# Attention and expert layers on one core: one piece of columns is loaded earlier, and three loads of rows are cut into 120 and 5 partitions

## The chip, the cores and the metric

The kernel runs on one core of a Trainium2 chip. The metric is the device time of one execution in microseconds. The kernel before took 200.63 us (median of 3 runs, 200.6 to 201.04). One further execution was profiled, and it took 200.79 us.

## The reference

Eight items (batch entries) of 56 tokens of width 256 go through a cross-attention block and then a mixture of eight experts. `ctx` holds 1500 context rows per item, used both as keys and as values. The shapes are `x` (8, 56, 256) and `ctx` (8, 1500, 256), all float32; the masks are all false.

```python
xn = layernorm(x)
q, k_new, v_new = xn @ wq.T, xn @ wk.T, xn @ wv.T
k = concat([ctx, k_new], axis=1)          # 1556 keys per item
v = concat([ctx, v_new], axis=1)
x = x + (softmax(q @ k.T / 16) @ v) @ wo.T
...
w = top_p_weights(softmax(xn2 @ router_w.T), 0.9)
for e in range(8):
    out = out + (silu(xn2 @ gate_w[e].T) * (xn2 @ up_w[e].T)) @ down_w[e].T * w[:, e:e+1]
x = x + out
```

## The kernel before, in words

The attention works on pairs of items (0 and 1, 2 and 3, 4 and 5, 6 and 7), one pair per pass of a loop of four passes. The host stores the context twice. `ctx_t` has it turned, so that a channel is a partition: an item is three parts of *columns*, each 128 partitions by 1000 floats, and the scores `q @ k.T` read them. `ctx_n` has it as *rows*, 12 chunks of 125 context rows: an item is again three parts, each of four chunks and 1024 floats wide, padded with zeros on the host from 125 to 128 partitions. The weighted sum of the values (`weighted_sum`, L1059) reads partitions 0 to 124 of them.

All loads stand in one program on the sync engine (SP), in an order written by hand, and go to one queue. Columns of item b go to slot b modulo 3 of `ring`, rows to slot b modulo 4 of `rows`. A load into a slot that is in use waits on SP: `load_columns` for the scores of the pair that had the slot (`score_ps`), `load_rows` for that pair's weighted sum (`pv_ps`). Everything behind the waiting load waits with it. Rows 0.0 means part 0 of the rows of item 0, and so on; the "fourth item" is item 3.

TensorE works in a fixed order. In pass n it computes the scores of pair n, then the weighted sum of pair n - 1. The first part of the scores of pair 1 is pulled forward into pass 0, behind the first transposes of `probs`: it needs columns 2.0 and 3.0. The weighted sum of the last pair stands behind the loop in three calls, the last of which needs rows 6.2 and 7.2. The experts follow, with their weights as the next items of the same queue (`first` and further items of `ring`).

A load counts 16 on its own semaphore when it has landed. `rows_arrived` gives the count that a reader of rows waits for; slots 0 to 3 have a semaphore for each part.

Of the kernel before, what the change touches and what calls it, by code (L numbers as in the profile page):

```python
# [28 lines left out]
P = 128  # L29
# [7 lines left out]
CP = KV // CH  # L37
SB = 3
# [7 lines left out]
CCOLS = (2 * KD + KD) * P  # L46
WCOLS = IC * CCOLS
TSLOTS, NSLOTS = 3, 4
HT = TOK // 2
EARLY, LATE, ALL = slice(0, HT), slice(HT, TOK), slice(0, TOK)  # L50
STEPS = [(u, EARLY) for u in range(IC)] + [(u, LATE) for u in range(IC)] + [(u, ALL) for u in range(IC, UNITS)]
# [12 lines left out]
def build(nc, xw, wproj, rw, ctx_t, ctx_n, wffn, out):  # L64
    with ExitStack() as ctx:
        def sb(name, shape, dt=F32):
            return ctx.enter_context(nc.sbuf_tensor(name, shape, dt))
# [4 lines left out]
        def sem(name):  # L72
            return ctx.enter_context(nc.semaphore(name))
# [10 lines left out]
        def gate_bank(s):  # L84
            if s < HALVES:
                return score_col[s % SB][:, 0:HT]
            if s == HALVES:
# [3 lines left out]
        def up_bank(s):  # L91
            if s < HALVES:
                return score_col[s % SB][:, HT:TOK]
            return up_full[s % 2][:, 0:TOK]
# [21 lines left out]
        rows = [sb(f"rows{i}", [P, CH * D]) for i in range(NSLOTS)]  # L116
# [74 lines left out]
        rows_in = [[sem(f"rows_in{i}_{part}") for part in range(SB)] for i in range(NSLOTS)]  # L191
# [33 lines left out]
        def ring_parts(item):  # L225


            if item < B:
                return [slice(j * KD * SC, (j + 1) * KD * SC) for j in range(SB)]
            return slice(0, WCOLS // 2), slice(WCOLS // 2, WCOLS)  # L230
# [4 lines left out]
        def ring_item(e):  # L235

            return B + e - 1
# [23 lines left out]

        def rows_arrived(eng, b, part):

            eng.wait_ge(rows_in[b % NSLOTS][part], 16 * (b // NSLOTS + 1))

        def queries(ap):

# [10 lines left out]
        @block.sync  # L278
        def _(sp):

            sp.dma_start(front[:, :], xw).then_inc(front_in, 16)

            def load_ring(item, src, part):
                c = ring_parts(item)[part]
                sp.dma_start(ring[item % TSLOTS][:, c], src[:, c]).then_inc(ring_in[item % TSLOTS][part], 16)

            def load_columns(b, part):
                if b >= TSLOTS:

                    sp.wait_ge(score_ps, SB * ((b - TSLOTS) // 2 + 1))  # L290
                load_ring(b, ctx_t[b], part)

            def load_rows(b, part):
                if b >= NSLOTS:

                    sp.wait_ge(pv_ps, (b - NSLOTS) // 2 + 1)
                c = slice(part * GC * D, (part + 1) * GC * D)
                sp.dma_start(rows[b % NSLOTS][:, c], ctx_n[b, :, c]).then_inc(rows_in[b % NSLOTS][part], 16)  # L298

            def load_weight_rows(e):  # L300
                one = w32T[e:e + 1, :].rearrange("r (a t) -> r a t", a=1).broadcast_to([1, P, TOK])
                sp.dma_start(wbs[e], one).then_inc(wb_in[e - 2], 16)

            def load_first(piece):

                c = (slice(0, 2 * CCOLS), slice(2 * CCOLS, 3 * CCOLS), slice(3 * CCOLS, WCOLS))[piece]
                sp.dma_start(first[:, c], wffn[0][:, c]).then_inc(first_in[piece], 16)

            def load_expert(e, part):
                item = ring_item(e)  # L310
                if e <= TSLOTS:
                    sp.wait_ge(score_ps, SB * ((item - TSLOTS) // 2 + 1))
                else:

                    sp.wait_ge(whi_done, IC * (e - TSLOTS + 1))
                    sp.wait_ge(wlo_done, IC * (e - TSLOTS + 1))
                load_ring(item, wffn[e], part)


            for part in range(SB):  # L320
                for b in (0, 1):
                    load_columns(b, part)

            sp.dma_start(wkv[:, :, :, :], wproj[:, 0:2]).then_inc(wp_in, 16)
            for part in range(SB):
                load_columns(2, part)
            load_rows(0, 0)
            load_rows(1, 0)
            load_rows(0, 1)
            for part in range(SB):  # L330
                load_columns(3, part)
            sp.dma_start(wo[:, :, :], wproj[:, 2]).then_inc(wo_in, 16)
            sp.dma_start(rws[:, :, :], rw).then_inc(rw_in, 16)
            for b, part in ((1, 1), (0, 2), (1, 2)):
                load_rows(b, part)

            for b in (4, 5):
                for part in range(SB):
                    load_columns(b, part)
            for part in range(SB):  # L340
                for b in (2, 3):
                    load_rows(b, part)
            for part in range(SB):
                for b in (6, 7):
                    load_columns(b, part)
            for part in range(SB):
                for b in (4, 5):
                    load_rows(b, part)
            for part in range(SB):
                for b in (6, 7):  # L350
                    load_rows(b, part)
                if part == 0:
                    load_first(0)
            load_first(1)
            load_first(2)
            load_expert(1, 0)
            load_expert(1, 1)
            for e in range(2, TSLOTS + 1):
                for part in range(2):
                    load_expert(e, part)  # L360
            sp.wait_ge(w32T_ready, 1)
            for e in range(2, E):
                load_weight_rows(e)
                if e + TSLOTS - 1 < E:
                    for part in range(2):
                        load_expert(e + TSLOTS - 1, part)
            sp.wait_ge(fin_ready, 2)
            sp.dma_start(out_v[:, 0:2, :], fin[0:PT, 0:2, :]).then_inc(out_done, 16)
            sp.wait_ge(fin_ready, 4)
            sp.dma_start(out_v[:, 3, :], fin[0:PT, 3, :]).then_inc(out_done, 16)  # L370
            sp.wait_ge(out_done, 3 * 16)
# [25 lines left out]
        def _(act):  # L397
# [7 lines left out]
            for h in range(2):  # L405
                c = slice(h * HT, (h + 1) * HT)
                for k in range(KD):
                    act.wait_ge(xT_ps, 2 * h + k + 1)
                    act.copy(xT[:, k, c], xT_banks[h][k][:, c]).then_inc(xT_act, 1)
            for h in range(2):  # L410
                c = slice(h * HT, (h + 1) * HT)
                for m in range(KD):
# [429 lines left out]
        def _(pe):  # L842
# [24 lines left out]
            def project_queries(h):  # L867

                c = slice(h * HT, (h + 1) * HT)
                for m in range(KD):  # L870
# [178 lines left out]
            def weighted_sum(o, j):  # L1049


                pe.wait_ge(*((pt_dve, 2 * o + 1) if j % 2 else (pt_act, 2 * o + j // 2 + 1)))
                rows_arrived(pe, 2 * o, j)
                rows_arrived(pe, 2 * o + 1, j)
                if o == 0 and j == 0:
                    pe.wait_ge(v_act, 1)
                for c in range(GC * j, GC * (j + 1)):
                    for h in range(2):
                        mm(ob[h * HALF:h * HALF + SQ, 0:D], probsT[0:CP, c * PT + h * SQ:c * PT + (h + 1) * SQ],  # L1059
                           rows[(2 * o + h) % NSLOTS][0:CP, c * D:(c + 1) * D], start=c == 0, stop=False,  # L1060
                           tile_position=(0, h * HALF), skip_group_check=True)
# [174 lines left out]
```

## Time and profile before

| | |
|---|---|
| median of 3 runs | 200.63 us (200.6 to 201.04) |
| the profiled execution's own time | 200.79 us |
| its span in the trace | 199.0 us |
| TensorE matmul busy | 194.6 us, 98% of the span |
| TensorE weight load, VectorE, ScalarE busy | 161.0, 133.8, 92.6 us |
| DMA | 41.09 MB |

The span runs from the first to the last instruction that the profiler saw; the 1.8 us between it and the execution's own time lie around it. A stretch of TensorE is best judged by the distance between the starts of its groups, since the ends of matmuls are modelled and a short wait can hide in a busy time. In the timeline x48 counts matmul passes: an f32 matmul of the program stands there as two.

### The profile page before, as it was taken

The page shows a single profiled execution, that of the slowest core. Times are in us where ns is not written, and L with a number is a line of the kernel's source. Part 1 is how long each engine was busy: PE and PEld are TensorE (multiplying, and loading weights), DVE is VectorE, ACT ScalarE, POOL GpSimd, SP SyncE. Part 2 cuts the span into 40 slices and gives each one's busy share as a digit, 9 for nine tenths or more (in the row PEclk, how much of TensorE's full clock was granted, in tenths as well). Part 3 has the DMA queues.
Part 4 walks back from the last instruction along what each step waited for, and adds up shares of the span by engine and source line. Part 5 has one row for each costly group of instructions (what it writes and reads, how often), then busy time and mean ns, then how long its engine had stood idle before and what let it go on. Part 6 is the DMA issues. An engine that isn't in the chain of part 4 may idle for free.

```text
span 199.0 us, 3339 instructions
## 1 busy us (share of the span) xinstructions
PE 194.6 (98%) x1194; PEld 161.0 (81%) x1194; DVE 133.8 (67%) x297; ACT 92.6 (47%) x194; POOL 1.7 (1%) x11
## 2 busy tenths in 40 slices
PE   8999999999999999999999999999999999999993
PEld 7846846546556759999999999999999999999993
DVE  0577352346548687696878867887877878878743
ACT  2315546306306675494545534535436345364440
POOL 3000000000000000000000000000000000000000
PEclk9999999999999999999999999999999999999998
DMA  6999999999999999601888692069189860000003
GB/s 230 380 415 409 403 406 407 408 407 410 404 409 415 407 414 416 263 0 7 27 237 134 173 185 12 3 246 112 8 282 77 27 27 0 0 3 0 0 3 92
DMA packets 11312, 41.09 MB, mean 206 GB/s; under 512 B 1376, under 2 KB 2592, under 8 KB 11296
## 3 DMA queue, kind: packets, MB, share of 16 engines
q1 hardware_dynamic: 11168, 40.76, 66.1%
q8 instruction: 10, 0.16, 0.3%
q10 hardware_dynamic: 128, 0.11, 0.2%
q14 instruction: 6, 0.05, 0.1%
HBM read 39.03 MB, written 0.46 MB: 198 GB/s over the span
## 4 chain that ended last, share of the span: by engine, by line
PE 86%; DMA 8%; SPq 3%; DVE 1%; issue 0%; POOL 0%; POOLq 0%
PE scores L946 30%; PE ptb L984 18%; PE ob L946 8%; DMA rows<-ctx_n 8%; PE scores L1082 8%; PE ob L1059 6%; SPq L298 2%; PE tail L854 2%; PE ptb L846 2%; PE mb L864 1%; PE mb L1045 1%; PE ob L911 1%; PE ptb L875 1%; DVE rows L839 1%; PE mb L911 1%; PE ob L901 1%
## 5 line engine op out<-in xcount | busy, mean ns | idle before, releaser
L490 ACT CAST hhi<-rows 128x448 fp32r<-128x448 f32 (+1 forms) x33 | 18.3, 555 | 49.9 <-DVE rows L771 48.0
L776 DVE TENSOR_TENSOR hlo<-rows,hhi 128x448 fp32r<-128x448 f32 (+1 forms) x33 | 20.1, 611 | 16.5 <-ACT hhi L490 16.2
L946 PE MATMUL scores<-x2hi,whi 128*128 128x448 f32 (+1 forms) x114 | 29.6, 341 | 0.0
L946 PE MATMUL scores<-x2hi,wlo 128*128 128x448 f32 (+1 forms) x114 | 29.3, 338 | 0.0
L946 PE MATMUL scores<-x2lo,whi 128*128 128x448 f32 (+1 forms) x114 | 29.2, 337 | 0.0
L662 DVE TENSOR_TENSOR wlo<-ring,whi 128x768 fp32r<-128x768 f32 x28 | 26.8, 958 | 2.2
L403 ACT CAST whi<-ring 128x768 fp32r<-128x768 f32 x28 | 23.2, 830 | 0.0
L1059 PE MATMUL ob<-rows,probsT 125*56 125x256 f32 x192 | 22.0, 381 | 0.2 <-DMA rows<-ctx_n 0.2
L984 PE MATMUL ptb<-hhi,whi 128*128 128x448 f32 x60 | 21.8, 363 | 0.0
L984 PE MATMUL ptb<-hhi,wlo 128*128 128x448 f32 x60 | 21.7, 362 | 0.0
L984 PE MATMUL ptb<-hlo,whi 128*128 128x448 f32 x60 | 21.6, 360 | 0.0
L1082 PE MATMUL scores<-ring,qT 128*64 128x500 f32 x96 | 21.4, 588 | 0.0
L946 PEld LDWEIGHTS scores<-x2lo,whi 128*128 128x128 f32 x114 | 20.2, 189 | 1.2
L946 PEld LDWEIGHTS scores<-x2hi,wlo 128*128 128x128 f32 x114 | 20.2, 189 | 1.0
L946 PEld LDWEIGHTS scores<-x2hi,whi 128*128 128x128 f32 x114 | 20.1, 189 | 1.0
L771 DVE TENSOR_TENSOR rows<-rows 128x448 f32<-128x448 f32 (+1 forms) x33 | 19.9, 609 | 0.8
L483 ACT ACTIVATE rows<-scores 128x448 f32<-128x448 f32 (+1 forms) x35 | 17.3, 497 | 5.9 <-PE scores L946 5.9
L1059 PEld LDWEIGHTS ob<-rows,probsT 125*56 125x56 f32 x192 | 12.9, 130 | 7.4 <-issue 1.1
L760 DVE TENSOR_TENSOR rows<-rows,scores 128x448 f32<-128x448 f32 (+1 forms) x22 | 11.6, 536 | 5.6 <-PE scores L946 4.5
L457 ACT ACTIVATE probs<-scores,nm,sq 128x500 f32<-128x500 f32 x12 | 9.1, 763 | 13.0 <-DVE nm L728 13.0
L1082 PEld LDWEIGHTS scores<-ring,qT 128*64 128x64 f32 x96 | 6.4, 137 | 10.8 <-issue 10.4
L701 DVE TENSOR_REDUCE mx<-scores 128x1 f32<-128x500 f32 x12 | 8.1, 678 | 7.7 <-PE scores L1082 7.7
(207 smaller groups left out, 256.6 us busy)
## 6 DMA issues: line engine op xcount, KB each, us to landing
rows<-ctx_n SPq DMA_DIRECT2D x24, 512.0 KB, 12.7
ring<-ctx_t SPq DMA_DIRECT2D x24, 500.0 KB, 8.2
ring<-wffn SPq DMA_DIRECT2D x14, 768.0 KB, 12.5
rows<-w32T SPq DMA_DIRECT2D x6, 224.0 KB, 11.2
front<-xw SPq DMA_DIRECT2D x1, 768.0 KB, 4.4
first<-wffn SPq DMA_DIRECT2D x1, 768.0 KB, 15.6
first<-wffn SPq DMA_DIRECT2D x2, 384.0 KB, 15.7
wkv<-wproj SPq DMA_DIRECT2D x1, 512.0 KB, 10.3
```

The costliest lines, as they stand in the source:

```text
L403: act.copy(whi[u // IC % 2][:, chunk_cols(u)], packed(u)).then_inc(whi_done, 1)
L457: act.activation(probs[:, j * SC:(j + 1) * SC], score_bank(j), ACT.Exp, bias=nm[:, n:n + 1], scale=sq[:, n:n + 1], accum_out=rs[:, 4 * n + ...
L483: act.activation(sil[s % 2][:, STEPS[s][1]], gate_bank(s), ACT.Silu).then_inc(silu_done, 1)
L490: act.copy(hhi[u % 2][:, t], hid[u % 2][:, t]).then_inc(hhi_done, 1)
L662: dve.tensor_tensor(wlo[u // IC % 2][:, chunk_cols(u)], packed(u), whi[u // IC % 2][:, chunk_cols(u)].bitcast(F32), ALU.subtract).then_inc ...
L760: dve.tensor_tensor(sw[u % SWS][:, t], sil[s % 2][:, t], up_bank(s), ALU.mult).then_inc(sw_done, 1)
L771: dve.tensor_tensor(hid[u % 2][:, t], sw[u % SWS][:, t], wbs[e][:, t], ALU.mult).then_inc(hid_done, 1)
L776: dve.tensor_tensor(hlo[u % 2][:, t], hid[u % 2][:, t], hhi[u % 2][:, t].bitcast(F32), ALU.subtract).then_inc(hlo_done, 1)
L946: ins = mm(dst, w[k], xx[:, k, t], start=n == 0, stop=n == 3 * KD - 1)
L984: ins = mm(y_ps[m], w[m], h[u % 2][:, :], start=u == 0 and i == 0, stop=u == UNITS - 3 and i == 2, skip_group_check=True)
L1059: mm(ob[h * HALF:h * HALF + SQ, 0:D], probsT[0:CP, c * PT + h * SQ:c * PT + (h + 1) * SQ], rows[(2 * o + h) % NSLOTS][0:CP, c * D:(c + 1) ...
L1082: ins = mm(scores[h * HALF:(h + 1) * HALF, j * BANK:j * BANK + SC], qT[:, k, n * PT + h * SQ:n * PT + h * SQ + HALF], ring[(2 * n + h) % T ...
```

## The change

Columns 3.0 are issued directly behind rows 0.0, ahead of rows 1.0; columns 3.1 and 3.2 follow rows 1.0; rows 0.1 go behind the two small weights `wo` and `rws`. Rows 0.0, 2.0 and 4.0 are loaded in two transfers each, partitions 0 to 119 and 120 to 124, where one of 128 partitions stood, and their readers wait for both. All other loads keep their 128 partitions, and no other engine's program changes.

```diff
+MOST = 120
+IN_TWO = ((0, 0), (2, 0), (4, 0))
...
         def rows_arrived(eng, b, part):
 
-            eng.wait_ge(rows_in[b % NSLOTS][part], 16 * (b // NSLOTS + 1))
+            transfers = sum(1 + ((i, part) in IN_TWO) for i in range(b % NSLOTS, b + 1, NSLOTS))
+            eng.wait_ge(rows_in[b % NSLOTS][part], 16 * transfers)
...
                 c = slice(part * GC * D, (part + 1) * GC * D)
-                sp.dma_start(rows[b % NSLOTS][:, c], ctx_n[b, :, c]).then_inc(rows_in[b % NSLOTS][part], 16)
+                for p in (slice(0, MOST), slice(MOST, CP)) if (b, part) in IN_TWO else (slice(0, P),):
+                    sp.dma_start(rows[b % NSLOTS][p, c], ctx_n[b, p, c]).then_inc(rows_in[b % NSLOTS][part], 16)
...
             load_rows(0, 0)
+            load_columns(3, 0)
             load_rows(1, 0)
-            load_rows(0, 1)
-            for part in range(SB):
-                load_columns(3, part)
+            load_columns(3, 1)
+            load_columns(3, 2)
             sp.dma_start(wo[:, :, :], wproj[:, 2]).then_inc(wo_in, 16)
             sp.dma_start(rws[:, :, :], rw).then_inc(rw_in, 16)
-            for b, part in ((1, 1), (0, 2), (1, 2)):
+            for b, part in ((0, 1), (1, 1), (0, 2), (1, 2)):
                 load_rows(b, part)
```

On SP, the loads from columns 2 (`ring2`) to the last rows of the first pair stand so before. Columns 3 go to `ring0`, and the first of them carries the wait for `score_ps`, the scores of pair 0:

```order
9 L285 DMA ring2<-ctx_t 128x1000 x3
10 L298 DMA rows0<-ctx_n 128x1024
11 L298 DMA rows1<-ctx_n 128x1024
12 L298 DMA rows0<-ctx_n 128x1024
13 L285 DMA ring0<-ctx_t 128x1000 [waits score_ps] x3
14 L332 DMA wo<-wproj 128x512
15 L333 DMA rws<-router 128x16
16 L298 DMA rows1<-ctx_n 128x1024
17 L298 DMA rows0<-ctx_n 128x1024
18 L298 DMA rows1<-ctx_n 128x1024
```

and so now:

```order
9 L288 DMA ring2<-ctx_t 128x1000 x3
10 L302 DMA rows0<-ctx_n 120x1024
11 L302 DMA rows0<-ctx_n 5x1024
12 L288 DMA ring0<-ctx_t 128x1000 [waits score_ps]
13 L302 DMA rows1<-ctx_n 128x1024
14 L288 DMA ring0<-ctx_t 128x1000 [waits score_ps] x2
15 L336 DMA wo<-wproj 128x512
16 L337 DMA rws<-router 128x16
17 L302 DMA rows0<-ctx_n 128x1024
18 L302 DMA rows1<-ctx_n 128x1024
19 L302 DMA rows0<-ctx_n 128x1024
20 L302 DMA rows1<-ctx_n 128x1024
```

The wait for the scores of pair 0 has moved ahead of two loads of rows, which until now were issued before it. From rows 1.1 on (row 16 before, row 18 now) the order is the old one.

Further down on SP, the rows of items 4 to 7 and the first expert's weights, before (items 4 and 5 use `rows0` and `rows1`, items 6 and 7 `rows2` and `rows3`):

```order
33 L298 DMA rows0<-ctx_n 128x1024 [waits pv_ps]
34 L298 DMA rows1<-ctx_n 128x1024 [waits pv_ps]
35 L298 DMA rows0<-ctx_n 128x1024 [waits pv_ps]
36 L298 DMA rows1<-ctx_n 128x1024 [waits pv_ps]
37 L298 DMA rows0<-ctx_n 128x1024 [waits pv_ps]
38 L298 DMA rows1<-ctx_n 128x1024 [waits pv_ps]
39 L298 DMA rows2<-ctx_n 128x1024 [waits pv_ps]
```

and now:

```order
36 L302 DMA rows0<-ctx_n 120x1024 [waits pv_ps]
37 L302 DMA rows0<-ctx_n 5x1024
38 L302 DMA rows1<-ctx_n 128x1024 [waits pv_ps]
39 L302 DMA rows0<-ctx_n 128x1024 [waits pv_ps]
40 L302 DMA rows1<-ctx_n 128x1024 [waits pv_ps]
```

Here one issue has become two, and nothing has changed its place.

## Rows read from the trace of the kernel before

**Rows 1.** The page: busy times, granted clock, DMA, in 40 slices

```profile
span 199.0 us, 3339 instructions
PE 194.6 (98%) x1194; PEld 161.0 (81%) x1194; DVE 133.8 (67%) x297; ACT 92.6 (47%) x194; POOL 1.7 (1%) x11
...
PEclk9999999999999999999999999999999999999998
DMA  6999999999999999601888692069189860000003
GB/s 230 380 415 409 403 406 407 408 407 410 404 409 415 407 414 416 263 0 7 27 237 134 173 185 12 3 246 112 8 282 77 27 27 0 0 3 0 0 3 92
```

**Rows 2.** Timeline of PE: start, us, what (count), idle before and releaser

```profile
44.41 5.35 PE L1059 MATMUL ob<-rows,probsT 125*56 125x256 f32 x48
49.59 0.60 PE L1069 MATMUL ob<-vn,probsT 112*56 112x256 f32 x4
...
58.87 5.46 PE L1059 MATMUL ob<-rows,probsT 125*56 125x256 f32 x48
64.13 0.63 PE L1069 MATMUL ob<-vn,probsT 112*56 112x256 f32 x4
...
69.86 1.94 PE L1059 MATMUL ob<-rows,probsT 125*56 125x256 f32 x16
71.95 1.94 PE L1059 MATMUL ob<-rows,probsT 125*56 125x256 f32 x16 [0.15 <-DMA rows<-ctx_n]
73.69 0.63 PE L1069 MATMUL ob<-vn,probsT 112*56 112x256 f32 x4
```

**Rows 3.** Chain that ended last: start, us, what

```profile
55.86 15.95 DMA rows<-ctx_n
71.81 0.14 issue
71.95 1.94 PE ob L1059 x16
```

**Rows 4.** Windows: length, busy by engine, clock, DMA share, GB/s

```profile
0.00:5.00 5.00, 4.01 (x18) 3.92 (x18) 0.00 (x0) 1.28 (x1) 1.66 (x11) 1.00 0.61 228
5.00:17.49 12.49, 12.45 (x66) 7.60 (x66) 8.48 (x29) 4.55 (x13) 0.00 (x0) 1.00 1.01 400
17.49:18.50 1.01, 1.01 (x6) 0.93 (x7) 1.01 (x2) 0.00 (x0) 0.00 (x0) 1.00 1.04 413
18.50:50.24 31.74, 31.73 (x243) 19.08 (x242) 13.37 (x42) 13.87 (x39) 0.00 (x0) 1.00 1.03 407
50.24:60.00 9.76, 9.76 (x71) 5.50 (x73) 5.11 (x14) 2.23 (x7) 0.00 (x0) 1.00 1.02 406
60.00:68.00 8.00, 8.00 (x73) 5.57 (x71) 6.13 (x30) 5.15 (x15) 0.00 (x0) 1.00 1.03 413
```

**Rows 5.** Timeline of SP: start, us, what (count)

```profile
7.03 1.63 SPq L298 DMA_DIRECT2D rows<-ctx_n  x3
17.49 1.28 SPq L285 DMA_DIRECT2D ring<-ctx_t  x3
```

**Rows 6.** DMA issues alone in 7.0:7.1, 8.2:8.3, 17.45:17.5: KB, us to landing

```profile
rows<-ctx_n SPq DMA_DIRECT2D x1, 512.0 KB, 12.9
...
rows<-ctx_n SPq DMA_DIRECT2D x1, 512.0 KB, 14.2
...
ring<-ctx_t SPq DMA_DIRECT2D x1, 500.0 KB, 6.3
```

**Rows 7.** Windows around the issue of a load at 129.85

```profile
129.85:130.80 0.95, 0.95 (x6) 0.89 (x6) 0.92 (x2) 0.00 (x0) 0.00 (x0) 1.00 0.00 0
130.80:130.90 0.10, 0.10 (x3) 0.09 (x2) 0.10 (x1) 0.00 (x0) 0.00 (x0) 1.00 0.63 184
```

**Rows 8.** Timeline of PE, first scores of pair 1

```profile
23.39 0.59 PE L846 MATMUL ptb<-ident,probs 120*125 120x120 f32 x4
23.92 1.90 PE L1082 MATMUL scores<-ring,qT 128*64 128x500 f32 x8
```

**Rows 9.** The page: DMA issues by kind

```profile
rows<-ctx_n SPq DMA_DIRECT2D x24, 512.0 KB, 12.7
...
rows<-w32T SPq DMA_DIRECT2D x6, 224.0 KB, 11.2
```

## The prediction

> **What bounds the kernel now.** I read the page first, then the timeline of PE, the chain, and last the windows and the issues of the loads. The page says that matmuls fill 98% of the span at full granted clock, and that loads move a steady 400 to 416 GB/s over the first 40% of it [rows 1]. So two things run at their limit side by side until about 80 us, and the question is which one waits for the other. A busy time can hide a wait, so I compare starts. The weighted sum of a pair takes 49.59 - 44.41 = 5.18 us when nothing is late; for pair 2 it takes 64.13 - 58.87 = 5.26 us, 0.08 more. In the last pair a third of it takes 73.69 - 71.95 = 1.74 us undisturbed, but from 69.86 to 71.95 it is 2.09 us, 0.35 more [rows 2]. The chain confirms it: its one long piece that isn't TensorE is the load issued at 55.86 (rows 7.2), which lands at 71.81; TensorE starts 0.14 us later [rows 3]. From there the experts run without a visible wait on a load.
>
> So TensorE loses 0.08 + 0.35 = **0.43 us** in all to late rows. That is the most that any order of loads can return here: 0.21% of 200.79. And since TensorE stands waiting at 71.95, the end of the kernel hangs on one number, when rows 7.2 land. A delay of x there costs x; an advance pays at most 0.43.
>
> **When do they land?** With KB of 1024 bytes the loads up to and including rows 7.2 are: front 0.79, 24 columns 12.29, wkv 0.52, wo and rws 0.27, 24 rows 12.58, the first piece of `first` 0.79, together 27.24 MB. Up to 68.00 the windows add up to 5.00 x 228 + 12.49 x 400 + 1.01 x 413 + 31.74 x 407 + 9.76 x 406 + 8.00 x 413 = 26.74 MB [rows 4]. The missing 0.5 MB take 1.2 us, so the average of the 16 DMA engines would be through at 69.2. The landing is at 71.81. A load has landed when its slowest engine is through, so the slowest engine is some 2.6 us behind the average (less whatever a landing itself takes, which I can't separate). The same sum at the third load of rows: 7.49 MB were issued up to it, 6.14 were moved at 17.49, the remaining 1.35 take 3.3 us, so average 20.8; it landed at 8.2 + 14.2 = 22.4, 1.6 us behind [rows 4 to 6]. The kernel's stall is made by one late engine, not by bandwidth.
>
> **The change part by part.**
>
> *Columns 3.0 earlier.* The first scores of pair 1 start at 23.92, and columns 3.0 land at 17.49 + 6.3 = 23.8 [rows 6, 8]. They were just in time. They now come two loads earlier, about 2 x 1.28 us (512 KB at 410 GB/s). TensorE didn't wait measurably, and even had it waited 0.1 us, that would only have shortened its wait at 71.95. Worth 0.00.
>
> *The wait on SP stands ahead of rows 1.0 and 0.1.* SP can't issue columns 3.0 before 17.49 [rows 5]. Before, 1.35 MB were still queued then. Now 1.05 MB less were issued, so 0.30 MB, 0.7 us of work, are left. A new load needs about 0.95 us from its issue until data flows: at 129.85 to 130.80 nothing moves, then it does [rows 7]. So the average DMA engine runs dry for 0.95 - 0.7 = 0.25 us. The slowest one doesn't: rows 0.0 land at 7.0 + 12.9 = 19.9 [rows 6], more than a microsecond after data flow again at 18.45. Engines that are ahead lose some of their lead, which nobody waits for. I take 0.00; the bounds are 0 and 0.95 us (an engine that was ahead here becomes the last one later). Behind this point the next load that SP holds back, at 50.24, has over ten loads ahead of it (rows 7.2, issued 5.6 us later, land after 16), so no second dry spell.
>
> *Rows 0.1 later.* They are used in the middle of the first weighted sum, beyond 30 us, and land about four loads later than 22.4, near 27.5. Hidden by the scores of pair 1.
>
> *Two transfers of 120 and 5.* SP pays three more issues of about 0.43 us (1.28 / 3 [rows 5]). The first falls ahead of a long wait, the other two where over 10 us of loads are queued: 0.00. If that cover were gone they would cost 1.3 us. Bytes: 3 of 128 partitions drop out three times, 37 KB, 0.1 us of the average. What matters is how rows are dealt to engines. An even deal of 128 is 8 per engine; 4096 bytes at 410 / 16 GB/s are 0.16 us. No load in this trace has another number of partitions coming from memory, so this is bounded. If 120 are dealt as 8 to each of 15 engines, and 5 as one to each of 5, then the 16th is spared 3 x 8 x 0.16 = 3.8 us, five engines get 3 x 0.16 = 0.48 us more, and ten are untouched. The low bound is the whole stall back, -0.43; the high bound is dealing to few engines: with 8 engines a load of 120 gives 15 each, 3 x 7 x 0.16 = +3.4 us. I take the deal over 15 as nearest to an even one, and the untouched engines as the likeliest home of the slowest: 0.00. The Trainium skill (DMA: Bandwidth & Descriptors, section on why a DMA increments its semaphore by 16) has a copy run on the largest number of engines up to 16 that divides the partitions, the lowest-numbered ones, so 15 and 5. By that rule the sum stays as it is; the trace can't show it.
>
> **Sum:** 0.00 + 0.00 + 0.00 + 0.00 on 200.79, the profiled execution. It stands 0.16 above the median, so the forecast for the median is 200.6.
>
> **The rivals.**
> 1. *No engine that matters is touched* (forecast): 10 of 16 engines are neither spared nor loaded. 200.6 us, own range 200.4 to 200.9.
> 2. *Faster: the slowest engine is the spared one.* It leads by 1.2 us at the end, and the next slowest decides. If that is 0.43 us earlier, all of the stall goes: 200.2. For it: one engine is clearly late [rows 3, 4], and it was late already at 22.4. Against it: a chance of one in 16 if engines are alike, and a ceiling of 0.43. The skill's same page (Latency and other measured facts) names engines 7 and 15 as usually slower, which would raise that to one in two; no row here names the engine.
> 3. *Slower: the slowest engine is among the five that get a ninth row.* +0.48 us on rows 7.2, 201.1. Chance 5 in 16 if alike. It decides from the point where the extra on the last engine passes 0.40 us.
> 4. *Slower: two engines meet at one part of SBUF.* When all engines read one partition (`w32T`), 224 KB took 11.2 us to land, and the page shows 27 GB/s [rows 1, 9], about what one engine alone moves (410 / 16 = 25.6). So a part of SBUF serves about one engine. If the deal of 120 sends two engines to the same part at once, a late engine takes up to twice the time for its 8 rows: 3 x 1.28 = +3.8, or 2.6 for the two loads behind the dry spell: 203.2 to 204.4. Partial overlap gives 201.5 and up. The 8-engine deal (204.0) ends in the same place. Against it: every part still takes no more rows than before. The skill's page SBUF — State Buffer (The DMA port swizzle) gives 16 ports of eight partitions in two groups of four, 32 apart; eight neighbouring partitions then touch two ports. The 27 GB/s agree with one port's share.
> 5. *Slower: the dry spell reaches the last engine.* +0.25 to +0.95, 200.9 to 201.6.
>
> **How the numbers follow.** Chances: forecast 0.50, rival 2 0.14, rival 3 0.16 (less than 5 in 16, because a lead of the second slowest also has to vanish elsewhere), rival 4 0.13, rival 5 0.07. About 0.2% (0.4 us) is what a measurement can tell from no change. Rival 2's 0.43 is at that edge, and I count most of it, 0.12, as faster. Slower: rivals 3 and 4 and a little of 5, 0.30. The rest, 0.58, is no change. The range starts at 200.2, where the stall is gone, and ends at 201.9, which leaves out the larger part of rival 4, about 1 in 10; the likeliest case's own range is 200.4 to 200.9.
>
> **What the profile after would show.** If right: TensorE's distance from 69.86 to the next third still near 2.0 us, rows 7.2 landing within 0.3 us of 71.8, SP's columns 3.0 still at 17.5, a dip in GB/s between 18.0 and 18.5 and nowhere else, and columns 3.0 landing near 21 to 22. Rival 2: no DMA wait ahead of the last third, and that third starting at 71.6. Rivals 3 and 5: the same wait, 0.2 to 1 us longer. Rival 4: GB/s below 400 where rows 2.0 and 4.0 pass (about 40 and 55 us), and waits already in the weighted sum of pair 1. I am wrong if the slowest engine isn't a fixed one but changes from run to run, since then the shift is a mixture of these cases, or if TensorE's own work moves, which nothing in the change touches.

## The result and the profile after

The changed kernel took 206.47 us (median of 4 runs, 206.1 to 206.74) against 200.75 us for the kernel before beside it. The ratio is 1.0281, with a 95% interval of 1.0268 to 1.0294: 5.7 us slower, outside the range of the prediction. The span of the profiled execution is 204.3 us, 5.3 us longer than before.

The page after, its lines on the clock and the DMA in 40 slices:

```profile
span 204.3 us, 3342 instructions
...
PEclk9999999999999999999999999999999999999999
DMA  6999999999999999920589596039459870000003
GB/s 232 396 414 301 398 409 407 314 346 406 384 276 410 412 411 416 405 87 2 19 40 320 45 307 23 3 94 246 17 164 179 27 26 7 0 3 0 0 3 90
```

The clock is as before. Three dips have appeared in the GB/s, in the 4th, the 8th and 9th and the 12th slice, where [rows 1] had 409, 408 and 407, and 409. The digits above them still say that the DMA engines were busy. Windows on the three places show it sharply (length, busy time by engine with counts, granted clock, DMA share, GB/s). After:

```profile
17.00:20.50 3.50, 3.49 (x24) 3.08 (x26) 1.90 (x3) 0.53 (x1) 0.00 (x0) 1.00 1.03 250
20.50:38.00 17.50, 17.22 (x140) 10.85 (x140) 6.55 (x18) 9.75 (x27) 0.00 (x0) 1.00 1.03 405
38.00:43.00 5.00, 4.88 (x22) 1.62 (x24) 1.75 (x3) 0.37 (x2) 0.00 (x0) 1.00 1.04 257
43.00:55.00 12.00, 10.61 (x89) 7.07 (x87) 5.46 (x23) 4.57 (x14) 0.00 (x0) 1.00 1.02 406
55.00:61.00 6.00, 4.96 (x24) 1.43 (x20) 2.04 (x4) 0.21 (x1) 0.00 (x0) 1.00 1.03 270
```

and the same three of before:

```profile
17.00:20.50 3.50, 3.50 (x21) 2.94 (x18) 1.95 (x4) 0.53 (x1) 0.00 (x0) 1.00 1.03 410
...
38.00:43.00 5.00, 5.00 (x26) 1.64 (x24) 1.99 (x5) 0.85 (x3) 0.00 (x0) 1.00 1.02 406
...
55.00:61.00 6.00, 6.00 (x50) 3.35 (x48) 3.31 (x13) 1.67 (x5) 0.00 (x0) 1.00 1.03 410
```

The DMA share is 1.02 to 1.04 in every row, so the engines weren't short of work. They were as busy as before and moved 250 to 270 GB/s in place of 406 to 410. The bytes not moved (each row's fall in GB/s times its length) are 3.5 x 160 + 5 x 149 + 6 x 140 = 560 + 745 + 840 KB, together 2.1 MB; at 408 GB/s that is 1.4 + 1.8 + 2.1 = **5.3 us**, the whole difference of the spans. The stretches begin about when rows 0.0, 2.0 and 4.0 come up in the queue, and between them the rate is the old one.

The single packets of the trace say how many engines this was. Between 56 and 58 us, the middle one of the packets of 4096 bytes took 161 ns before and 294 ns after, and the shortest one after took 226 ns. So in that stretch no engine wrote a row at its old pace.

The page also counts packets. Before, and after:

```profile
DMA packets 11312, 41.09 MB, mean 206 GB/s; under 512 B 1376, under 2 KB 2592, under 8 KB 11296
DMA packets 11315, 41.05 MB, mean 201 GB/s; under 512 B 1388, under 2 KB 2604, under 8 KB 11299
```

Of the small packets, 128 are the rows of `rws`, 64 bytes each. The other 1376 - 128 = 1248 are 78 x 16, and 78 is the number of transfers that the page lists: one small packet for each engine that takes part. Three loads in two transfers each add 12 small packets, 4 per load, which fits 15 + 5 engines in place of 16.

The timeline of PE shows where that lands (start, us, what, idle before and releaser):

```profile
44.56 0.45 PE L1117 MATMUL tail<-kT,qT 128*64 128x56 f32 x8
45.14 1.94 PE L1063 MATMUL ob<-rows,probsT 125*56 125x256 f32 x16
47.70 1.94 PE L1063 MATMUL ob<-rows,probsT 125*56 125x256 f32 x16 [0.62 <-DMA rows<-ctx_n]
50.27 1.94 PE L1063 MATMUL ob<-rows,probsT 125*56 125x256 f32 x16 [0.63 <-DMA rows<-ctx_n]
52.02 0.63 PE L1073 MATMUL ob<-vn,probsT 112*56 112x256 f32 x4
...
54.58 3.57 PE L1086 MATMUL scores<-ring,qT 128*64 128x500 f32 x16
59.20 1.90 PE L1086 MATMUL scores<-ring,qT 128*64 128x500 f32 x8 [1.04 <-issue]
...
75.16 1.94 PE L1063 MATMUL ob<-rows,probsT 125*56 125x256 f32 x16
77.26 1.94 PE L1063 MATMUL ob<-rows,probsT 125*56 125x256 f32 x16 [0.15 <-DMA rows<-ctx_n]
79.00 0.63 PE L1073 MATMUL ob<-vn,probsT 112*56 112x256 f32 x4
```

The weighted sum of pair 1 took 5.18 us before [rows 2]; from 45.14 to 52.02 it takes 6.88. Its thirds are 2.56 us apart, twice 1.28, since each third needs one load for each of two items and now goes at the pace of the loads. Two thirds of the scores of pair 3 start at 54.58, and the last third waits until 59.20. The profile names no releaser there, but the last columns of pair 3, issued at 45.6, land 13.5 us later, at 59.1. The last wait, which decided before, is the same size: 77.26 - 75.16 = 2.10 us against 2.09. The chain after has the load that ends it (start, us, what):

```profile
61.22 15.90 DMA rows<-ctx_n
77.12 0.14 issue
```

Rows 7.2 land at 77.12, 5.31 us later than in [rows 3]. This is the one number on which the end hangs, as the prediction said.

### The profile page after: what moved, and what is told of

The parts are those of the page before. It is cut to its first block, busy times and chain, and to the rows that moved or that the text cites. A ratio compares the mean times of both kernels' runs of the same rounds, so it can differ in the third digit from the quotient of the medians.

```text
span 204.3 us, 3342 instructions
## 1 busy us (share of the span) xinstructions
PE 195.8 (96%) x1194; PEld 161.6 (79%) x1194; DVE 133.7 (65%) x297; ACT 92.6 (45%) x194; POOL 1.7 (1%) x11
## 4 chain that ended last, share of the span: by engine, by line
PE 75%; DMA 16%; SPq 6%; DVE 1%; issue 1%; POOL 0%; POOLq 0%
PE scores L950 29%; PE ptb L988 18%; DMA rows<-ctx_n 16%; PE ob L950 8%; PE scores L1086 5%; SPq L302 5%; PE tail L858 2%; PE ob L1063 2%; PE ptb L850 1%; PE ob L915 1%; PE ptb L879 1%; DVE rows L843 1%; PE mb L915 1%; PE ob L905 1%; PE mb L868 1%
## 5 line engine op out<-in xcount | busy, mean ns | idle before, releaser
L1063 PE MATMUL ob<-rows,probsT 125*56 125x256 f32 x192 | 22.8, 382 | 2.8 <-DMA rows<-ctx_n 2.6
L1086 PE MATMUL scores<-ring,qT 128*64 128x500 f32 x96 | 22.1, 590 | 1.4 <-issue 1.3
L1063 PEld LDWEIGHTS ob<-rows,probsT 125*56 125x56 f32 x192 | 13.7, 130 | 10.1 <-issue 5.2
```

The lines of the kernel that those rows point to most:

```text
L1086: ins = mm(scores[h * HALF:(h + 1) * HALF, j * BANK:j * BANK + SC], qT[:, k, n * PT + h * SQ:n * PT + h * SQ + HALF], ring[(2 * n + h) % T ...
```

## The experiments

All changes are to the kernel before, unless it is said. In the expectations, theory A is that the loads of 120 partitions send two DMA engines to one part of SBUF, and each then moves half as fast. Beside the runs, the kernel before had medians of 200.74 to 200.86 us.

**1. The new order alone** (the changed kernel without the cut).

```diff
-IN_TWO = ((0, 0), (2, 0), (4, 0))
+IN_TWO = ()
```

> The new order of the loads, with every load of rows in one transfer of 128 partitions. Theory A (two DMA engines meet at one part of SBUF while a load of 120 partitions passes, and each then moves half as fast): the order costs nothing, 200.4 to 200.9 us, and no stretch below 380 GB/s up to 80 us except a dip of a few tenths of a microsecond near 18. Theory B (the wait on SP, now ahead of two loads, runs the queue dry): most of the 5.7 us stays, 203 or more, with a gap in GB/s after 17.5.

200.85 us against 200.80, ratio 1.0004 (0.9995 to 1.0014). The order costs nothing. The small dip is there (windows, columns as above):

```profile
17.50:18.00 0.50, 0.50 (x4) 0.47 (x3) 0.50 (x2) 0.00 (x0) 0.00 (x0) 1.00 1.28 417
18.00:18.50 0.50, 0.50 (x5) 0.46 (x4) 0.17 (x1) 0.21 (x1) 0.00 (x0) 1.00 0.94 260
18.50:19.00 0.50, 0.50 (x4) 0.47 (x3) 0.00 (x0) 0.33 (x1) 0.00 (x0) 1.00 0.76 272
19.00:19.50 0.50, 0.50 (x5) 0.46 (x4) 0.00 (x0) 0.00 (x0) 0.00 (x0) 1.00 1.00 400
```

It misses 0.14 MB, 0.34 us of the average engine, where the prediction had 0.25. It looks different from the three dips, as the DMA share falls to 0.76. And the end doesn't feel it (timeline of PE):

```profile
69.47 1.94 PE L1063 MATMUL ob<-rows,probsT 125*56 125x256 f32 x16
71.58 1.94 PE L1063 MATMUL ob<-rows,probsT 125*56 125x256 f32 x16 [0.17 <-DMA rows<-ctx_n]
```

**2. The cut alone** (the changed kernel with the old order of loads).

```diff
             load_rows(0, 0)
-            load_columns(3, 0)
             load_rows(1, 0)
-            load_columns(3, 1)
-            load_columns(3, 2)
+            load_rows(0, 1)
+            for part in range(SB):
+                load_columns(3, part)
...
-            for b, part in ((0, 1), (1, 1), (0, 2), (1, 2)):
+            for b, part in ((1, 1), (0, 2), (1, 2)):
```

> The old order, with rows 0.0, 2.0 and 4.0 in transfers of 120 and 5 partitions. Theory A: the whole loss, 205.5 to 206.8 us, with three stretches at 210 to 330 GB/s. Theory B: 200.6 to 201. Theory C (the deal alone: five engines get a ninth row): 201.1.

206.12 us against 200.80, ratio 1.0266 (1.0252 to 1.0280), and the three stretches are there, at 269, 260 and 265 GB/s. The cut carries the loss.

**3. One load cut.** The changed kernel with the old order of loads, as in experiment 2, and only rows 4.0 in two transfers.

```diff
-IN_TWO = ((0, 0), (2, 0), (4, 0))
+IN_TWO = ((4, 0),)
```

> The old order, with only rows 4.0 cut into 120 and 5 partitions. Theory A with a cost that does not depend on the place: a third of the loss, 202.5 us. Theory A with a cost that grows with how far the engines are apart (some 2.8 us here against 1.8 us at rows 0.0): 202.3 to 202.8, one slow stretch of about 4 to 5 us near 53 to 58. Theory C: 200.8.

203.10 us, ratio 1.0112 (1.0097 to 1.0127): 2.3 us for one load of 512 KB. That is more than a third of 5.3. If the three costs add up, they are not equal, as the three stretches of 1.4, 1.8 and 2.1 us above aren't either.

**4. Two even halves.** Again the old order and rows 4.0 alone, now as two loads of 64 partitions, which can be dealt evenly over 16 engines. The diff is against the changed kernel.

```diff
-MOST = 120
+MOST = 64
...
-                for p in (slice(0, MOST), slice(MOST, CP)) if (b, part) in IN_TWO else (slice(0, P),):
+                for p in (slice(0, MOST), slice(MOST, P)) if (b, part) in IN_TWO else (slice(0, P),):
```

> The old order, with only rows 4.0 cut, into partitions 0 to 63 and 64 to 127: every engine gets four rows of each, eight in all as before. Theory A: each half reaches only half of the parts of SBUF, so two engines meet at each, and it costs 1.3 us or more (202 to 202.8) although the deal is even; GB/s near 210 to 300 for some 3 to 5 us. Theory C (the uneven deal is what costs): within 0.2 us of the kernel before, GB/s unchanged.

Three executions took 203.02, 203.05 and 203.47 us, and their ratio is 1.0118 (1.0102 to 1.0133), 2.4 us. A fourth, the profiled one, took 501.52 us and is left out; its cause is open. The profile below is of one further execution, of 203.56 us.

> The same kernel as halves_40, for a profile of it at its usual time. Theory A (two engines at one part of SBUF): one stretch near 53 to 58 us at 210 to 300 GB/s with the DMA engines busy all the time, and TensorE's waits begin behind it. Theory C (uneven deal): GB/s near 405 throughout, which its 203.26 us speaks against already.

```profile
50.00:52.00 2.00, 2.00 (x20) 1.78 (x17) 1.10 (x3) 0.71 (x2) 0.00 (x0) 1.00 1.08 407
52.00:54.00 2.00, 2.00 (x13) 0.74 (x13) 0.89 (x4) 0.85 (x3) 0.00 (x0) 1.00 1.01 226
54.00:56.00 2.00, 1.79 (x10) 0.38 (x6) 0.83 (x2) 0.00 (x0) 0.00 (x0) 1.00 1.02 239
56.00:58.00 2.00, 1.36 (x8) 0.57 (x8) 0.52 (x1) 0.00 (x0) 0.00 (x0) 1.00 1.04 313
58.00:60.00 2.00, 2.00 (x22) 1.39 (x18) 0.92 (x3) 0.39 (x2) 0.00 (x0) 1.00 1.01 397
```

The same picture: engines busy, little over half the rate, for about five microseconds. The page counts the packets:

```profile
DMA packets 11328, 41.09 MB, mean 204 GB/s; under 512 B 1392, under 2 KB 2608, under 8 KB 11312
```

1392 is 16 more than before, so each of the two halves ran on all 16 engines. An even deal costs as much.

**5. Two transfers of all 128 partitions**, half the columns each, for rows 4.0 in the old order.

```diff
+IN_TWO = ((4, 0),)
...
-                sp.dma_start(rows[b % NSLOTS][:, c], ctx_n[b, :, c]).then_inc(rows_in[b % NSLOTS][part], 16)
+                mid = (part * GC + GC // 2) * D
+                for c in (slice(c.start, mid), slice(mid, c.stop)) if (b, part) in IN_TWO else (c,):
+                    sp.dma_start(rows[b % NSLOTS][:, c], ctx_n[b, :, c]).then_inc(rows_in[b % NSLOTS][part], 16)
```

> The old order; rows 4.0 come in two transfers of all 128 partitions, two chunks each. As a control for two transfers in the place of one (another issue, another landing): theory A says it costs nothing, 200.6 to 201.0 us and no slow stretch. Theory D (any second transfer costs, by its issue and landing): 202 to 203.

200.84 us against 200.86, ratio 1.0001 (0.9992 to 1.0011). The GB/s stay at 399 to 412 between 50 and 60 us. A second transfer is free here; its issue and its landing hide.

**6. Only the 120.** Rows 4.0 in the old order without their last five partitions: the kernel leaves out these context rows, and its result is wrong. The diff is against the kernel of experiment 3.

```diff
-                for p in (slice(0, MOST), slice(MOST, CP)) if (b, part) in IN_TWO else (slice(0, P),):
+                for p in (slice(0, MOST),) if (b, part) in IN_TWO else (slice(0, P),):
```

> The old order; rows 4.0 come in one transfer of 120 partitions, and the last five are left out (they keep the rows of item 0, so five of 125 context rows of each chunk in this part are wrong). Theory A: the 120 carry the loss, at least 1.6 of the 2.3 us, 202.4 to 203.1. Theory E (the five rows do it, four of which lie next to each other): at most 201.1.

203.10 us against 200.86, ratio 1.0113 (1.0098 to 1.0128). The loss stays, 2.2 us of 2.3, although fewer bytes move.

```profile
DMA packets 11303, 41.06 MB, mean 204 GB/s; under 512 B 1375, under 2 KB 2591, under 8 KB 11287
```

1375 is one less than before, so the 120 partitions ran on 15 engines; eight rows fewer and one small packet fewer are the 9 packets that are missing in all.

**7. Five rows more.** One more load behind rows 4.0, of five partitions into a tile that nothing reads.

```diff
+                if (b, part) == (4, 0):
+                    sp.dma_start(spare[120:CP, :], ctx_n[b, 120:CP, c]).then_inc(spare_in, 16)
...
+            sp.wait_ge(spare_in, 16)
```

> The old kernel with one more transfer of five partitions (120 to 124) behind rows 4.0, into a tile that nothing reads. Theory A: four of the five rows go to one part of SBUF, one after the other, at most 0.6 us, so 200.7 to 201.4. Theory E (the five rows carry the loss): 202.5 to 203.1.

201.24 us against 200.86, ratio 1.0018 (1.0008 to 1.0027): 0.4 us, for 20 KB. Behind a whole load the five cost something; behind the 120 it doesn't show, as experiments 3 and 6 both took 203.10 us.

**8 and 9. The same 64 rows to two places.** One more load behind rows 4.0, into a spare tile. Bytes, rows in memory and number of partitions are equal; only the partitions written differ. Each kernel has one of the two lines.

```diff
+                if (b, part) == (4, 0):
+                    sp.dma_start(spare[0:64, :], ctx_n[b, 0:64, c]).then_inc(spare_in, 16)    # low
+                    sp.dma_start(spare[32:96, :], ctx_n[b, 0:64, c]).then_inc(spare_in, 16)   # middle
...
+            sp.wait_ge(spare_in, 16)
```

> The old kernel with one more load behind rows 4.0, 64 rows of the context into partitions 0 to 63 of a tile that nothing reads. Its 262 KB alone are 0.64 us of the queue. Theory A (two engines at one part of SBUF): 0.64 us and 0.7 us or more beside it, as the four rows of each of 16 engines meet at half of the parts: 202.1 to 203.3 us, with a stretch below 300 GB/s. Theory F (the memory side, or a load of any number of partitions but 128, is slow): the same as spare_middle.

203.09 us against 200.74, ratio 1.0118 (1.0104 to 1.0132).

> As spare_low, the same 64 rows of the context, but into partitions 32 to 95 of the spare tile. If a part of SBUF holds partitions p to p+3 and p+32 to p+35 (p below 32, or from 64 to 95), these 64 partitions lie four in each of 16 parts, and theory A says only the 0.64 us of its bytes: 201.3 to 201.6 us, GB/s above 390 throughout. Theory F: the same as spare_low, 202.1 or more.

201.38 us, ratio 1.0031 (1.0020 to 1.0043). Partitions 32 to 95 cost 0.64 us, what their 262 KB take at 410 GB/s; partitions 0 to 63 cost 2.35. The windows of low, and then of middle:

```profile
52.00:54.00 2.00, 2.00 (x14) 1.07 (x15) 1.41 (x4) 1.03 (x4) 0.00 (x0) 1.00 1.08 355
54.00:56.00 2.00, 2.00 (x12) 0.71 (x10) 0.68 (x1) 0.00 (x0) 0.00 (x0) 1.00 1.01 270
56.00:58.00 2.00, 2.00 (x11) 0.50 (x7) 0.68 (x1) 0.00 (x0) 0.00 (x0) 1.00 1.01 289
```

```profile
52.00:54.00 2.00, 2.00 (x11) 0.71 (x12) 0.79 (x3) 0.58 (x3) 0.00 (x0) 1.00 1.01 398
54.00:56.00 2.00, 2.00 (x12) 0.71 (x10) 1.00 (x2) 0.00 (x0) 0.00 (x0) 1.00 1.03 410
56.00:58.00 2.00, 2.00 (x14) 1.01 (x11) 1.00 (x3) 0.00 (x0) 0.00 (x0) 1.00 1.03 410
```

In the packets between 56 and 58 us, the shortest ones of 4096 bytes took 159 ns in both. Of those of low, 60% took over 200 ns; of those of middle, none did.

This pair shows where the loss is made. Nothing on the memory's side differs, so it comes from the partitions that are written. That engines meet at one part of SBUF is what fits it. That the 120 partitions, which reach every part, lose in the same way, because their rows fall to other engines than the rows of a load of 128, is argued from it and from the same picture in the windows; no run shows the engine that writes a row.

**10. 112 and 13 partitions.** Rows 4.0 in the old order. The diff is against the kernel of experiment 3.

```diff
-MOST = 120
+MOST = 112
```

> The old order; rows 4.0 come as 112 and 13 partitions. Seven rows for each of 16 engines is an even deal, but seven neighbours do not match the groups of four. Theory A: again 1.5 to 2.6 us, 202.3 to 203.4. Theory G (the loss comes from using 15 engines instead of 16): 200.8 to 201.2.

203.03 us against 200.74, ratio 1.0112 (1.0099 to 1.0126). The page counts 1389 small packets, 13 more than before, which is 16 engines for the 112 and 13 for the rest. So it isn't the use of 15 engines either.

**11. A try for a faster version**: let rows 7.2 land before the first weights.

```diff
                     load_rows(b, part)
-                if part == 0:
-                    load_first(0)
+            load_first(0)
             load_first(1)
```

> A try for a faster version: the old kernel with the first expert's first piece (768 KB, 1.9 us of the queue) behind rows 7.2 in place of ahead of rows 6.1. TensorE's wait for rows 7.2 (0.35 us) should go: 200.4 us. Against it: the piece lands at about 71.8 in place of 66.7, and the splits of the first weights on ScalarE and VectorE then start some 4 us later, with VectorE's work for the last pair's tokens behind them; if that chain is late, 201 to 203 us.

206.21 us against 200.74, ratio 1.0291 (1.0266 to 1.0317). It failed, and the loss is beyond what was expected. The wait for rows 7.2 did go (two thirds of the weighted sum in one piece, 70.47 to 73.96, 3.49 us or twice 1.745), but then (timeline of PE):

```profile
70.47 3.67 PE L1058 MATMUL ob<-rows,probsT 125*56 125x256 f32 x32
73.96 0.60 PE L1068 MATMUL ob<-vn,probsT 112*56 112x256 f32 x4
78.03 0.64 PE L845 MATMUL tail<-ident,xn 112*128 112x112 f32 x2 [3.46 <-DVE xn L599]
```

VectorE's split of the late weights stands ahead of the next layer norm in its program (they land at 71.74, and the split ends at 74.5), and TensorE idles 3.46 us. Around the end of that idle time the granted clock is lower (windows):

```profile
76.00:78.00 2.00, 0.00 (x0) 0.00 (x0) 1.72 (x10) 1.99 (x4) 0.00 (x0) 0.95 1.01 415
78.00:80.00 2.00, 1.97 (x10) 1.97 (x11) 2.00 (x3) 1.05 (x3) 0.00 (x0) 0.50 1.02 418
80.00:84.00 4.00, 4.00 (x33) 4.00 (x32) 2.04 (x8) 1.48 (x4) 0.00 (x0) 0.85 0.72 295
```

It is 0.50, 1.2 GHz, for all of 78 to 80 and part of the next window, at most (1 - 0.50) x 2 + (1 - 0.85) x 4 = 1.6 us of work. The starts give it more closely. The transposes of that layer norm start at 78.03, 3.78 us later than in the kernel before (74.25), and those of the one after it at 85.76 against 80.61, 5.15 us later. So 3.8 us are the wait and what was late ahead of it, and 1.4 us the clock, together the 5.1 us by which the span grew (204.1 against 199.0). No version here beats the kernel before.

## Why the prediction was wrong, step by step

**What bounds the kernel** held as far as it was tested. The end followed the landing of rows 7.2 one for one, 5.31 us later with a span 5.3 us longer. That no order could gain more than 0.43 us was not tested, as no order here gained anything. "One late engine" was too simple: the 16 increments that count the landing of rows 7.2 came from 69.02 to 71.81 us before, 69.96 on average, and the last but one 0.6 us ahead of the last.

**Columns 3.0 earlier, worth 0.00:** right. They landed at 17.01 + 4.9 = 21.9, as forecast, and nothing was gained by it. **The wait on SP ahead of two loads, 0.00:** right (experiment 1), its dry spell 0.34 us against 0.25. **Rows 0.1 later:** hidden, as said.

**"Two transfers of 120 and 5 ... I take the deal over 15 as nearest to an even one, and the untouched engines as the likeliest home of the slowest: 0.00":** this step failed. It measured +5.3 us (206.12 against 200.80, experiment 2). The deal itself was right, and the packets of the changed kernel fit it: 15 + 5 engines. But the prediction counted rows per engine and asked which engine was last, and the count hardly matters: an even deal of 64 and 64 costs about the same for one load, 2.4 us against 2.3. No engine stood untouched either. The 16 increments of rows 7.2 came from 71.92 to 77.12 us after, so even the first of them was 2.9 us later. The high bound of the step, +3.4 us for a deal over 8 engines, was also too low, because it too was a count.

**Rival 4** had the mechanism, with a chance of 0.13 and 2.6 to 3.8 us, and both of its signs came: GB/s far below 400 where rows 2.0 and 4.0 pass (257 and 270), and waits of 0.62 and 0.63 us in the weighted sum of pair 1. Its own evidence weighed too little: the trace of before showed the 16 engines together at 27 GB/s on one partition [rows 1, 9], one engine's rate, and nothing in it spoke for a deal of 120 that avoids such meetings. "Every part still takes no more rows than before" was true of the load as a whole and beside the point. At 25.6 GB/s for each engine and about 27 for one part, a part has hardly any time free for a row of another engine; that is an estimate from these two numbers, not a measurement.

Its price was too small, too. It had each late engine take twice its 1.28 us, once for each load. The slow stretches last 3.5, 5 and 6 us, and cost 1.4, 1.8 and 2.1. The engines are 1.6 us apart at rows 0.0 and 2.7 at rows 4.0 (first to last increment, before: 18.26 to 19.89 and 53.13 to 55.86). So while the last of them write their rows of the cut load, the first are already in the next load of 128 and can share parts with them. That this spread is what stretches it is argued, not shown. A simple growth with the spread fits badly: rows 4.0 cut alone cost 2.3 us, as the third of three 2.1, with the engines further apart by then (3.65 us in the changed kernel against 2.57 in experiment 3, increments of rows 3.2).

**The other rivals:** the spared engine can be seen. Of the 16 increments of rows 7.2 after, the first stands 2.4 us ahead of the second, where before it was 0.2 us. Whether it is the one on which the end hung before can't be told; its lead bought nothing here. The ninth row (+0.48) can't be told apart beside 5.3 us. For rival 2 the prediction leans on the Trainium skill's page DMA: Bandwidth & Descriptors (Latency and other measured facts) for engines 7 and 15. The page ties their slowness to loads that GpSimd issues; all loads of this kernel that matter here are issued by SP, so it doesn't speak for "one in two".

The Trainium skill's page SBUF — State Buffer, The DMA port swizzle, puts partitions in groups of four on 16 ports, each group p to p+3 with the group 32 above it, so that 0 to 63 reach eight ports and 32 to 95 all 16. The runs agree: 2.35 against 0.64 us for the same bytes (experiments 8 and 9). The Trainium skill's page DMA: Bandwidth & Descriptors (Rules for kernel authors) advises one transfer of 128 partitions in place of two halves, as they only serialize. Here the halves did worse than serialize: 2.4 us on top of the 1.28 us that the load takes anyway.

## What to carry to other kernels

When loads run at the full rate in a row, keep every one at the full 128 partitions, even if three of them are padding: one load cut into 120 and 5, 112 and 13 or 64 and 64 cost 2.3 to 2.4 us, while a cut along the columns was free. GB/s that fell while the DMA engines' busy share stayed at 1.0 went with partitions that engines had to share here; in experiment 1, where the queue ran short, both fell. The page's count of small packets tells how many engines a load ran on. If a rival has its evidence in a row of the profile and the forecast has only a count, give the rival more than 0.13.

## What the runs showed of the hardware

The partitions written, not the bytes or the number of partitions, set the rate: with 64 more rows into partitions 32 to 95 the queue ran at 398 to 410 GB/s, and with the same rows into 0 to 63 it fell to 270. A load of 128, 112 or 64 partitions ran on 16 engines, one of 120 on 15, one of 13 on 13 and one of 5 on 5, by the small packets. Five rows of 4 KB into partitions 120 to 124 cost 0.4 us, eight times their bytes' share (20 KB at 410 GB/s are 0.05 us). A wait of TensorE of 3.5 us was followed by about 3 us at half the granted clock, which added 1.4 us.
